# A convolution, attention and expert block: the experts' first layer in fp16 products, an inverse transform in fp32, and filler products in TensorE's waits

**Trace summary.** How to read it: one execution, slowest core, us unless ns; L and a number is a source line. 1 busy time by engine, 2 the same in 40 slices (tenths; PEclk the granted TensorE clock), 3 DMA queues, 4 the chain that set the end, 5 groups by cost and what they waited for, 6 DMA issues and landing times.

```text
span 448.9 us, 7288 instructions
## 1 busy us (share of the span) xinstructions
PE 376.0 (84%) x2526; PEld 274.4 (61%) x2526; DVE 263.6 (59%) x661; ACT 181.5 (40%) x381; POOL 159.2 (35%) x145
## 2 busy tenths in 40 slices
PE   0899998999799799798979867815999999999805
PEld 0646765566456565455525834614999999999604
DVE  3558664479984369966999768584222222222265
ACT  1324565435443335231321252421655666666303
POOL 3204354325232212105410411105466666665400
PEclk9999999999999999996999659855999999999958
DMA  8910000000000057000009142021222222222197
GB/s 243 391 47 1 1 1 1 1 0 2 1 1 1 1 143 233 0 1 1 0 4 324 50 140 95 0 94 60 71 95 94 96 95 95 89 89 72 58 294 280
DMA packets 23349, 36.68 MB, mean 82 GB/s; under 512 B 7345, under 2 KB 16433, under 8 KB 22929
## 3 DMA queue, kind: packets, MB, share of 16 engines
q1 hardware_dynamic: 17184, 23.76, 15.6%
q0 software_dynamic: 3952, 10.37, 7.6%
q10 hardware_dynamic: 2176, 2.10, 1.4%
HBM read 26.91 MB, written 9.31 MB: 81 GB/s over the span
## 4 chain that ended last, share of the span: by engine, by line
PE 55%; DVE 23%; issue 8%; DMA 5%; POOL 4%; ACT 2%; SPq 2%; DVEq 0%; POOLq 0%; ACTq 0%
PE ps L1273 18%; PE ps L1521 12%; PE ps L1533 11%; PE ps L1376 5%; DMA cols<-in_L_conv_bv_dram 2%; POOL tiles L496 2%; PE ps L1501 2%; PE ps L1491 2%; DVE top_of L836 2%; DMA tiles<-expert_rows_dram 2%; PE ps L1655 1%; PE ps L1480 1%; POOL l L490 1%; DVE work L875 1%; DVE u_h L849 1%
## 5 line engine op out<-in xcount | busy, mean ns | idle before, releaser
L1521 PE MATMUL ps<-late 128*128 128x128 f32 x468 | 78.4, 281 | 0.0
L1521 PEld LDWEIGHTS ps<-late 128*128 128x128 f32 x468 | 74.9, 197 | 5.7
L496 POOL TENSOR_TENSOR tiles<-tiles 128x512 f16<-128x512 f32 x32 | 38.3, 1218 | 87.0 <-ACT tiles L669 87.0
L1533 PE MATMUL ps<-l,late 128*128 x234 | 69.1, 381 | 0.0
L1152 DVE TENSOR_TENSOR late<-ps,qk 128x256 f32<-128x256 f32 x39 | 16.5, 424 | 79.5 <-PE ps L1533 79.5
L727 ACT ACTIVATE late<-ps,b_sb 128x128 f32<-128x128 f32 x117 | 34.4, 365 | 46.8 <-PE ps L1521 46.8
L1376 PE MATMUL ps<-u_h,tiles 128*128 128x256 f16 x256 | 46.2, 279 | 6.4 <-DVE u_l L850 6.4
L544 POOL DMA_INDIRECT expert_rows_dram<-late,idx x39 | 38.4, 985 | 32.0 <-DVE late L1152 32.0
L540 POOL DMA_INDIRECT late<-token_rows_dram,idx x39 | 37.9, 971 | 29.6 <-DVE idx L1114 18.1
L1273 PE MATMUL ps<-l 128*128 128x512 f16 x192 | 44.2, 380 | 0.7 <-DVE l L753 0.7
L719 ACT ACTIVATE late<-l 128x768 f32 x39 | 32.8, 843 | 13.4 <-issue 13.4
(11 more groups left out here) (305 smaller groups left out, 695.2 us busy)
## 6 DMA issues: line engine op xcount, KB each, us to landing
l<-in_L_ffn_W_dram SPq DMA_DIRECT2D x16, 384.0 KB, 5.7
l<-in_x_dram SPq DMA_DIRECT2D x4, 512.0 KB, 8.4
token_rows_dram<-val SPq DMA_DIRECT2D x2, 1024.0 KB, 4.0
tiles<-expert_rows_dram SPq DMA_DIRECT2D x8, 256.0 KB, 4.9
work<-expert_rows_dram SPq DMA_DIRECT2D x8, 256.0 KB, 7.6
l<-in_inv_f_dram SPq DMA_DIRECT2D x1, 1536.0 KB, 6.8
out_dram<-l SPq DMA_DIRECT2D x3, 512.0 KB, 2.9
qk<-in_L_ffn_b_dram SPq DMA_DIRECT2D x8, 128.0 KB, 5.2
```

The source lines that it names most:

```text
L496: PL.tensor_tensor(Pt[1][:, n % 2, s], prob[:, n % 2, s], Pt[0][:, n % 2, s], ALU.subtract).then_inc(p_low, 1)
L1521: last = PE.matmul(psh[s % 2][:, m * P:(m + 1) * P], w1_now[s % 2][:, k * H + m * P:k * H + (m + 1) * P], xT[:, s % 2, k * P:(k + 1) * P], ...
L1533: last = PE.matmul(psy[s % 2], hf[:, s % 3, m * P:(m + 1) * P], weight_out(s, m), start=(m == 0), stop=(m == HC - 1))
```

**Starting point.**

| | us |
|---|---|
| median of 3 runs | 450.31 |
| the profiled execution | 450.71 |
| its span | 448.9 |
| TensorE busy (matmul) | 376.0 |
| VectorE busy | 263.6 |
| ScalarE busy | 181.5 |
| GpSimd busy | 159.2 |

**Reference program.**

```python
x = x + conv1x1(softmax_attention(group_norm(x)))        # 2 images, 1024 tokens of 256
t = tokens(x)                                           # (2, 1024, 256)
# autocorrelation attention, 8 heads of 32
Q, K, V = (ln(t) @ W.T + b for W, b in ...)
corr = irfft(rfft(Q) * conj(rfft(K)))                   # over the 1024 tokens
w, delays = top_k(corr.mean(-1), 13); w = softmax(w)
t = t + (sum_k w[k] * roll(V, delays[k])) @ Wo.T + bo
# mixture of 8 experts, 2 of them for each token
gates = softmax(top_2(ln(t) @ Wg + bg))
t = t + sum over the 2 experts: gate * (gelu(ln(t) @ W1[e] + b1[e]) @ W2[e] + b2[e])
```

**Modification.**

- *First layer of the experts.* W1 is loaded in fp32 into two staging places (`stage`, by turns), ScalarE makes its high part (`first_high`) and VectorE its low part (`first_low`), both in fp16, in the place where the fp32 weights lay. The splits are put at given places of both engines' lists: experts 0 and 1 in `delays(0)`, 2 and 3 after `w_fold(0)`, 4 and 5 in `delays(1)`, 6 and 7 before the last odd half of `inverse(1)`. In the loop the gathered rows get a high part (ScalarE, from PSUM) and a low one (VectorE), `hidden` is 18 fp16 products of 128 columns, and its weights are read where they lie, with 12 addresses a tile from registers (`hidden_addresses`). ScalarE's weight copy goes.
- *The inverse transform* and the output projection are fp32 products of unsplit operands. The even halves of both channel halves come first. `apply_delays` makes the spectrum in two halves, all on VectorE; GpSimd's and ScalarE's parts of it go, and so do the splits of Y and of the context. The fp32 table is loaded once, the two fp16 tables no longer.
- *Fillers.* `keep_busy` issues n products of 512 columns on a bank that is about to be filled (or is spare): 8 before correlate(0), 6 in each weight spectrum, 5 in out_project(1), 14 before rank, 24 before perm, 16 before the loop.

The diff, cut to its core:

```diff
+        inv32 = sb("inv_sb", [P, TAB])
...
+        first_16 = view(l0, 0, [E, 4 * CC * H], F16)
+        stage = [view(late, 16 + 3 * i, [CC * H], F32) for i in range(2)]
...
+            def first_load(e):
+
+                if e >= 2:
+                    sp.wait_ge(we_low, e - 1)
+                sp.dma_start(stage[e % 2].rearrange("p (k h) -> p k h", k=CC),
+                             g["L1_ffn_W1"][e].rearrange("(k p) h -> p k h", p=P)).then_inc(stage_in[e % 2], 16)
...
+            wait_taken(sp, FIRST["I0"] + 3)
             for e in range(4, 6):
-                expert_load(e)
+                second_load(e)
+            for e in range(6, 8):
+                first_load(e)
...
+            def first_high(e):
+
+                act.wait_ge(stage_in[e % 2], 16 * (e // 2 + 1))
+                if e == 0:
+                    act.wait_ge(sums_full, B * NT)
+                if e == 4:
+                    wait_taken(act, FIRST["I0"] + 3)
+                if e == 6:
+                    act.wait_ge(filled, fills("gate0")[1] + 1)
+                ACTV(first_16[:, E - 1 - e, 0:CC * H], stage[e % 2], ACT.Identity).then_inc(we_high, 1)
...
             x_high(1, 1)
+            for e in range(2):
+                first_high(e)
             delays(0)
-            take_qkv(1, range(5))
-            y_hi(0)
-            take_qkv(1, range(5, NT))
-            cx_hi(0)
+            take_qkv(1, range(SPLIT))
+            for e in range(2, 4):
+                first_high(e)
+            take_qkv(1, range(SPLIT, NT))
+            for e in range(4, 6):
+                first_high(e)
             delays(1)
             turned_tokens(0)
-            y_hi(1)
             normal_rows(0)
-            cx_hi(1)
+            for e in range(6, 8):
+                first_high(e)
...
             for i in range(TILES + 1):
-                gelu_expert = expert if i else None
                 if i < TILES:
-                    expert = act.value_load(where[0:1, i:i + 1], min_val=0, max_val=E - 1)
+                    act.wait_ge(x_turned, i + 1)
                     if i >= 2:
                         act.wait_ge(hid_full, i - 1)
-                    ACTV(w1_now[i % 2], experts[:, bass.ds(expert, 1), 0:CC * H].rearrange("p a c -> p (a c)"), ACT.Identity).then_inc(w1_copied, 1)
+                    ACTV(xT[:, i % 2, 0, :], psx[i % 2], ACT.Identity).then_inc(x_high_made, 1)
...
+            def first_low(e):
+
+                dve.wait_ge(we_high, e + 1)
+                V.tensor_tensor(first_16[:, E - 1 - e, CC * H:2 * CC * H], stage[e % 2], first_16[:, E - 1 - e, 0:CC * H], ALU.subtract).then_inc(we_low, 1)
...
+                for e in range(4 * b, 4 * b + 2):
+                    first_low(e)
...
+                for half in (1, 0):
+                    a = slice(2 * half, 2 * half + 2)
+                    vr, vi = heads(val[b][:, 0::2, :][:, a, :]), heads(val[b][:, 1::2, :][:, a, :])
+                    yr, yi = heads(Y32[:, 0::2, :][:, a, :]), heads(Y32[:, 1::2, :][:, a, :])
+                    rr, ii, ri, ir = (heads(t[:, a, :]) for t in (*prod[b], *prod_pool[b]))
+                    V.tensor_tensor(rr, vr, wide(pairs[:, :, 0, :], a), ALU.mult)
+                    V.tensor_tensor(ii, vi, wide(w[0], a), ALU.mult)
+                    step(V.tensor_tensor(ri, vr, wide(w[0], a), ALU.mult))
+                    V.tensor_tensor(yr, rr, ii, ALU.subtract)
+                    step(V.tensor_tensor(ir, vi, wide(w[3], a), ALU.mult))
+                    V.tensor_tensor(yi, ri, ir, ALU.add).then_inc(y_ready, 1)
...
+                wait_taken(dve, f)
+                for m in range(CC):
+                    f = banks[CC + m]
+                    if (b, m) == (1, 1):
+                        for e in range(6, 8):
+                            first_low(e)
+                    full(f)
                     ee = ehalf[b][:, m, QUARTER:HALF + QUARTER]
-                    first = V.tensor_tensor(cx32[:, m, 0:HALF], ee, bank(fo), ALU.add)
+                    first = V.tensor_tensor(cx32[:, m, 0:HALF], ee, bank(f), ALU.add)
                     if m == 1:
...
-                dve.wait_ge(x_turned, s + 1)
-                if s >= 2:
-                    dve.wait_ge(hid_full, s - 1)
-                V.tensor_copy(xT[:, s % 2, :], psx[s % 2]).then_inc(x_taken, 1)
+                dve.wait_ge(x_high_made, s + 1)
+                V.tensor_tensor(xT[:, s % 2, 1, :], psx[s % 2], xT[:, s % 2, 0, :], ALU.subtract).then_inc(x_taken, 1)
...
+            for e in range(2, 4):
+                first_low(e)
...
+            def keep_busy(dst, n):
+
+                for _ in range(n):
+                    PE.matmul(dst, qkvW[0][:, 0, 0:P], qkvW[0][:, 0, 0:512], start=True, stop=True)
...
+                keep_busy(dst, 0 if b else 8)
...
+                keep_busy(dst, 6)
...
-                pe.wait_ge(inv_in, 32)
-                pe.wait_ge(y_low, 2 * b + 2)
                 for m in range(CC):
-                    cs_ = slice(m * P, (m + 1) * P)
                     dst = fill(f"I{b}")
+                    pe.wait_ge(y_ready, 2 * b + 1)
                     for which in range(2):
-                        last = product(dst[:, which * QUARTER:(which + 1) * QUARTER],
-                                       [(hl(Y, S, 4 + 2 * which + k, cs_), tuple(even(t, which, k) for t in inv)) for k in range(2)])
+                        for k in range(2):
+                            last = PE.matmul(dst[:, which * QUARTER:(which + 1) * QUARTER], Y32[:, 4 + 2 * which + k, m * P:(m + 1) * P],
+                                             even(inv32, which, k), start=(k == 0), stop=(k == 1))
                     last.then_inc(filled, 1)
-                    product(fill(f"I{b}"), [(hl(Y, S, k, cs_), tuple(odd(t, k) for t in inv)) for k in range(4)]).then_inc(filled, 1)
+                for m in range(CC):
+                    dst = fill(f"I{b}")
+                    pe.wait_ge(y_ready, 2 * b + 2)
+                    for k in range(4):
+                        last = PE.matmul(dst, Y32[:, k, m * P:(m + 1) * P], odd(inv32, k), start=(k == 0), stop=(k == 3))
+                    last.then_inc(filled, 1)
 
             def out_project(b, chunks=range(NT)):
 
-                pe.wait_ge(cx_low0, b + 1)
                 pe.wait_ge(bo_ready, 1)
                 for j in chunks:
-                    if j in (0, NT // 2):
-                        pe.wait_ge(cx_low1, 2 * b + 1 + 2 * j // NT)
-                    product(fill(f"O{b}")[:, 0:C], [(hl(cx, S, k, slice(j * P, (j + 1) * P)), hl(woW, S, k, S)) for k in range(CC)],
-                            [(ones[:, :], t) for t in bo16]).then_inc(filled, 1)
+                    whole = fill(f"O{b}")
+                    dst = whole[:, 0:C]
+                    if j == 0:
+                        keep_busy(whole, 5 if b else 0)
+                        wait_taken(pe, FIRST[f"I{b}"] + 2)
+                        pe.wait_ge(cx_half, b + 1)
+                    if j == NT // 2:
+                        wait_taken(pe, FIRST[f"I{b}"] + 3)
+                    for k in range(CC):
+                        PE.matmul(dst, cx32[:, k, j * P:(j + 1) * P], woW[:, k, :], start=(k == 0), stop=False)
+                    for i, row in enumerate(bo16):
+                        last = PE.matmul(dst, ones[:, :], row, start=False, stop=(i == 1))
+                    last.then_inc(filled, 1)
...
+            def weight_in(s, l, k, m):
+                at = at_expert[s % 16] * EXPERT_BYTES + 2 * (l * CC * H + k * H + m * P)
+                return expert_bytes[:, bass.ds(at, 2 * P)].bitcast(F16)
+
+            def hidden_addresses(s):
+
+                for m in range(HC):
+                    for k in range(CC):
+                        for l in range(2):
+                            pe.lower_ap(weight_in(s, l, k, m), for_matmul_weights=True)
...
-                pe.wait_ge(w1_copied, s + 1)
                 if s >= 2:
                     pe.wait_ge(gelu_done, s - 1)
                 for m in range(HC):
-                    for k in range(CC):
-                        last = PE.matmul(psh[s % 2][:, m * P:(m + 1) * P], w1_now[s % 2][:, k * H + m * P:k * H + (m + 1) * P], xT[:, s % 2, k * P:(k + 1) * P],
-                                         start=(k == 0), stop=(k == CC - 1))
-                        if (m, k) == (HC - 1, CC - 1):
+                    for n, (l, r, k) in enumerate([(l, r, k) for k in range(CC) for l, r in ((0, 0), (0, 1), (1, 0))]):
+                        last = PE.matmul(psh[s % 2][:, m * P:(m + 1) * P], weight_in(s, l, k, m), xT[:, s % 2, r, k * P:(k + 1) * P],
+                                         start=(n == 0), stop=(n == 3 * CC - 1))
+                        if (m, n) == (HC - 1, 3 * CC - 1):
...
+            dst = fill("rank")
+            keep_busy(dst, 14)
...
             dst = fill("perm")
+            keep_busy(dst, 24)
...
+            spare_bank = 6 if bank_of(FIRST["perm"]) == 7 else 7
```

(12 more changed lines are left out.)

146 lines of the change are left out of this document (46 added, 100 removed).

**After the run.** New time over old: 0.9736, so faster.

The changed kernel takes 438.52 us, the median of 4 runs (437.48 to 440.83), against 450.75 us (449.87 to 451.54) beside it on the same chip. The ratio is 0.9736 with a 95% interval of 0.9692 to 0.9781. It is faster, by about 12 us where 17 were forecast; 438.5 lies in the range (427 to 443), above the forecast of 434.0. In a second comparison the ratio was 0.9662 (0.9605 to 0.9719). Some executions of the changed kernel and its variants are over 1.5% longer than the fastest, at a lower granted clock, and most ratios leave them out, so that a ratio can be lower than the medians beside it give. The execution profiled here took 437.48 us, 435.7 of them span.

The account below looks back on a forecast made before the run. TensorE alone was taken to bound the expert loop, chains through VectorE and ScalarE the stage before it. From 450.71 us, -3.1 + 0 - 0.4 - 2.5 - 11.5 = -17.5 gives 433.2, with handovers 434; range 427 to 443.

Parts of the forecast that it names:

- Hidden: Expert loop: 18 fp16 products at 0.0555 us each take 1.00 us a tile instead of 1.31.
- Rival (c): Hidden in the loop: weight loads set the pace, 0.082 us a pair; ends at 452, slower; chance 0.09.
- 37 tiles save 37 x 0.31: Expert loop: with hidden cheaper a tile is 2.54 us instead of 2.847, saving 11.5 us in all.
- (a): Low clock and GpSimd's pace: middle -0.8, ranks +1.9, start -0.5, loop -10.6; 441 us; chance 0.13.
- (b): Expert loop: chain through ScalarE and VectorE sets a tile of about 2.7, saving 5.5 us; 440; chance 0.08.
- Loop start: Before the expert loop: fillers raise the clock, third step begins about 313.5 instead of 316.06, 2.5 us less.
- Middle: Spectra of both images and the output projection: -0.6 - 4.3 + 1.75 = -3.1 us.
- the path named: Image 1: VectorE and ScalarE work through the first context half lets the projection begin +20.1 us after the weight spectrum.
- Ranks and permutation: Before the loop: 14 rank fillers taken as 0, up to 1.9 us delay possible; 24 perm fillers give 0.4 less.
- Splits: First-layer weight splits on VectorE: pairs fit waits of 2.04 and 2.18 us; uncovered, each pair costs up to 1.8 us.
- Rival (d): Inserted splits: each pair arrives late on VectorE and image 1 gains nothing; 439 us; chance 0.08.
- Its signs: Tile 2.54 to 2.56, hidden 0.055 apart, clock 1.0 from rank, projection about 271 or earlier, GpSimd waiting only for issue.

Follow-up runs that it names:

- Two orders: Changed kernel with a tile's three results products in a row, behind the transposes (433.09 us) or in the middle of the hidden products (437.61 us).
- the wide product: Changed kernel with one added, unread fp16 product of 256 columns ahead of each results product: 445.39 us, ratio 0.9875 to the kernel before.
- the order behind the transposes: Changed kernel with a tile's three results products in a row right behind the transposes, hidden after them: 433.09 us, ratio 0.9577 to the kernel before.

**Why the prediction was right, and where it missed.**

**Hidden, right.** 18 products in 1.00 us, records 0.056 apart, loads covered, 0.31 saved on hidden itself. Rival (c), a pair at 0.08 us, is false. The Trainium skill (TensorE: Matmul & The Clock Gate, section Back-to-back issue gap) gives about 81 ns a pair in a sustained stream, which this trace contradicts, and N / 2.4 + 2.5 (an estimate of 56 ns for 128 columns) for the isolated product, which is what the stream here sustains.

**The tile, mis-sized: the term "37 tiles save 37 x 0.31".** The sum priced the results products at their old cost (12 units of 0.1095) while it changed what stands ahead of them; their mean price rose with it. They cost 3 x 0.055 = 0.165 more a tile, because an fp32 load of 0.11 us stands behind an fp16 product of 0.056. 0.31 - 0.16 = 0.15 to 0.16 a tile is left, 5.9 us of the 11.5. Two orders and the wide product show the cause, and the order behind the transposes gets the 2.53 back. That the measured time fell near rivals (a) and (b) is chance: (b) named 2.7 a tile through ScalarE and VectorE, but TensorE is never idle; GpSimd (a) waits in each tile. Nor is the nearness of 438.5 to 434 all merit: the loop gave 5.6 us less than summed and the middle 1.8 more.

**Loop start, mis-sized.** The step that began at 316.06 (now 309.82) begins 8.43 us after the first gather is issued, against 9.89: 1.5 us instead of 2.5. The fillers kept the clock up for the first hidden, but the gathers' landing then set the pace (TensorE waits 0.80 and 1.40 us for them).

**Middle, right in kind, larger in size.** From the shift products to the end of the gates it took 85.22 us instead of 90.13: 4.9 less where 3.1 was summed, and 0 for the gate. By parts: to the end of the second weight spectrum 1.4 less (0.6 summed), from there to the projection 5.1 less (4.3), projection with its transposes 2.3 more (1.75), gates 0.4 and 0.8 less (the first is inside the 5.1). Image 1's projection began at 268.81, 20.2 us after the weight spectrum's end, and by the path named: ScalarE's rows and halves, VectorE's split, the last context half (+20.1 predicted). Two terms were off. The clock stayed at 1.00 in image 0's part, which the working had only half counted on, and in three of seven traces of this code it did not (107.92 to 110.22 us to the loop instead of 104.6). And a projection chunk takes 1.38 us, not 1.30 (1.08 of before plus 0.22): the first fp32 record behind a bias row costs 0.320 where the others take 0.216. The rest of what the bias rows cost has nothing to do with fp32. The kernel before, where all is fp16, shows it:

```profile
235.95 0.27 PE L1273 MATMUL ps<-woW_h,late 128*128 128x256 f16 x1
236.16 0.28 PE L1273 MATMUL ps<-ub_h,ones 1*128 1x256 f16 x1
236.27 0.27 PE L1273 MATMUL ps<-ub_l,ones 1*128 1x256 f16 x1
236.47 0.28 PE L1273 MATMUL ps<-woW_h,late 128*128 128x256 f16 x1
```

A record of 128 rows ahead of a bias row lasts 0.205 until the next start, and a bias row ahead of 128 rows 0.200, where fp16 records of 256 columns in a row are 0.109 apart. That is 0.09 to 0.10 more at each, and the kernel after pays the same at both places. Why the fp32 record behind a bias row pays 0.10 more on top, though the row has 256 columns, isn't shown. Gates took 3.45 us instead of 4.2, also by the clock.

**Ranks and permutation, right in this execution.** The 14 fillers ran 4.87 us, part at the low clock (0.65), and delayed the ranks by 4.82 - 4.58 = 0.24. In two other traces of the same code the gap was 5.72 and 6.04 us: the rival's delay (a), at 1.1 to 1.5 us where it said 1.9. From the ranks to the permutation 7.21 against 7.33.

**Splits, right for four experts.** The pair at 190.99 ended as the odd correlation arrived, the pair at 203.08 left VectorE 0.32 us of wait. The pair of experts 6 and 7 did cost, 1.8 us ahead of image 1's projection by the variant that moves it; the working had it in its path only as one low part and two halves of ScalarE. Rival (d), that image 1 gains nothing, is false. GpSimd's cross products slow VectorE's 512 elements from 0.69 to 1.64 and 1.75 us, which the earlier trace rows showed in 2.92 for 1024. The Trainium skill (SBUF — State Buffer, section Who interferes with whom) has it that a VectorE instruction with two SBUF inputs contends with a GpSimd one that reads SBUF; the trace agrees.

**Its signs.** Hidden's spacing and the projection's start came as named. The tile (2.69), a clock of 1.0 from the ranks on (0.72 ahead of the loop) and a GpSimd with no wait but issue (14.2 us of waits) did not.

**What to carry to other kernels.**

When the type of one product in a busy stream of TensorE is changed, price its neighbours too: an fp32 product wants as long a product ahead of it as its weight load lasts (0.11 us for 128 columns), so keep fp32 products together, behind fp32 work or a wide fp16 product of as many rows. One-row products, such as a bias, cost about 0.09 us at each change to and from 128 rows, in fp16 too: put them next to each other. A gain off the loop has to be measured over several executions and by its stage, since the places where the clock falls differ from one execution to the next and a low stretch can eat it. Before more is taken off the busiest engine, leave most of its work out once and see how far the next one lets the loop go: here 2.56 us a tile.

**Not expected of the hardware.**

Stretches of the same instructions ran at clock 1.00 in one execution and 0.50 in another (201.7 to 210.9 us above), and the time of the changed kernel followed the granted clock: 435.79 us at a mean of 0.969, 443.0 at 0.952, 444.12 at 0.943. The clock also fell in a stretch in which TensorE had no gap. Products of 128 rows and one-row products that alternate cost more than either in a row (a projection chunk 1.38 us alternating, 1.23 with half the changes), and that is so in fp16 alone (1.08 us a chunk of before, where eight records at 0.109 would be 0.87). And fp16 products of 128 columns with new weights each, addressed from registers, ran 0.056 us apart.
